# Filler products on TensorE in the gaps of the first attention heads and at the end of the preparation, on eight cores

## The chip, the cores and the metric

The kernel runs on all 8 cores of one Trainium2 chip (two dies, cores 0 to 3 and 4 to 7). The metric is the device time in microseconds of the slowest core.

## The reference

The reference computes, for a batch of 2 sequences of 1024 tokens with 128 channels, an attention block and then two layers of local attention with a gated feed-forward part. The part that matters here is the attention, with 16 heads:

```python
q = concat(q_nope, rope(q_rope)); k1 = concat(k_nope, rope(k_rope))
scores = (x @ w_imp)[..., 0]
_, idx = top_k(scores, 32); idx = sort(idx)
sel = take(x, idx); ks = sel @ w_selk; vs = sel @ w_selv
kw = x @ w_wink; vw = x @ w_winv
a1 = attn(q, k1, v1, causal); a2 = attn(q, ks, vs); a3 = attn(q, kw, vw, causal)
out = (g0 * a1 + g1 * a2 + g2 * a3) @ w_proj
```

Both parts are added to their inputs after a layer norm: `x = x + attention(layernorm(x))`, and `x = x + layers(layernorm(x))`.

## The kernel before

Four cores share a sequence. Each has 384 query tokens of its own (three tiles of 128) and the 1024 keys in front of their end. Three stages follow one another, each a block of instructions for the five engines, and no engine begins a block before all have ended the one before.

**The preparation** (`prepare`, L92 to L386) loads the inputs, normalises the tokens, and makes the latents, the values and the keys shared by all heads. On TensorE it ends with the products `values(6)` and `values(7)` (L364). ScalarE and VectorE copy these from PSUM to `V` (L291, L243). `yTh` is the normalised input, transposed and rounded; ScalarE writes it at L313.

**The attention** (`latent_attention`, L474) runs through one list, `STEPS`, on all engines: each engine walks the list and does what is its own of each step. The first heads' order is the table `RAMP` (L414), written by hand; then a table `SLOT` is repeated head by head. Most steps have a pair of PSUM banks out of a ring of three (banks 0 to 5). A step that fills a pair waits until the last one in it has been read. Bank 6 (`OUT`) gathers a head's weighted values, bank 7 (`ACC`) the projected output of all heads.

The steps of `RAMP` that are named below are these. `q u` and `k u` make head u's queries and keys (L575, L580 to L582). `qr`, `qh` and `ql` turn the queries by position (VectorE) and split them in a high and a low part (ScalarE, GpSimd); `kr`, `kh` and `kl` do this for the keys. `ynT` transposes the normalised tokens of the sequence (L645). `imp` makes their scores (L650). `top`, `cand`, `pick`, `need`, `back` and `kept` find the 32 best on VectorE with two DMA round trips. `keep` and `rank` (L672, L665, L667) turn the choice into ranks, `sel` (L677) gathers the chosen tokens, `selv` and `selk` (L682, L687) make their values and keys. `wvo` (L660) folds two weights, which ScalarE spreads in eight copies (L785). `mx u a j` is a product whose row maxima VectorE takes (L591 to L593, L872), `mt` (L598) transposes the maxima, and `S u i` is the score product of head u and key tile i (L609 to L611), whose exponential ScalarE takes (L765). `W` weights the values (L627).

**The later layers** (`later_layers`, L1049) follow.

Of the kernel before, what the change touches and what calls it, by code (L numbers as in the profile page):

```python
# [23 lines left out]
P = 128  # L24
# [14 lines left out]
BANK = 512  # L39
# [52 lines left out]
def prepare(nc, ins, K, late, ps, S):  # L92
# [3 lines left out]
    with ExitStack() as ctx:  # L96
# [56 lines left out]
        @block.sync  # L153
        def _(sp):
            for c in range(2):
                sp.dma_start(x[:, chunk(c), :], x_v[:, chunk(c), :]).then_inc(S(f"x_loaded{c}"), 16)
            for dst, src in small:
                sp.dma_start(dst, src).then_inc(S("small_loaded"), 16)
            for dst, src in first:
                sp.dma_start(dst, src).then_inc(S("first_loaded"), 16)  # L160
            for dst, src in weights:
                sp.dma_start(dst, src).then_inc(S("weights_loaded"), 16)
            sp.wait_ge(S("weights_loaded"), WEIGHTS)
# [168 lines left out]
        @block.tensor  # L332
        def _(pe):

            pe.wait_ge(S("ident_loaded"), 16)
            for t in range(KT):
                pe.wait_ge(S("y_ready"), t + 1)
                mm = pe.transpose(ps[:, t // CH, P * (t % CH):P * (t % CH + 1)], y[:, t, :], ident[:])
                if t % CH == CH - 1:
                    mm.then_inc(S("yT_full"), 1)  # L340

            pe.wait_ge(S("small_loaded"), SMALL)
            for n, w in enumerate((wdk, wdv)):
                for g in range(QUADS):
                    pe.transpose(ps[:, 6, P * n + KVL * g:P * n + KVL * (g + 1)], w[:, P * g:P * (g + 1)], ident[0:KVL, 0:KVL])
            for g in range(QUADS):
                mm = pe.transpose(ps[:, 7, QL * g:QL * (g + 1)], wqn[:, P * g:P * (g + 1)], ident[0:QL, 0:QL])
            mm.then_inc(S("weightsT"), 1)

            for t in range(KT):  # L350
                if t % CH == 0:
                    pe.wait_ge(S("yT"), t // CH + 1)
                lo, at = 0 if t >= KT - QT else QL, BANK // 2 * (t % 2)
                mm = pe.matmul(ps[:, 2 + t // 2, at + lo:at + QL + LAT], yT[:, P * t:P * (t + 1)], wlat[:, lo:QL + LAT], start=True, stop=True)
                if t % 2:
                    mm.then_inc(S("lat_full"), 1)

            def values(t):
                if t == 0:
                    pe.wait_ge(S("first_loaded"), 16 * len(first))  # L360
                    pe.wait_ge(S("wqnT"), 1)
                if t >= 2:
                    pe.wait_ge(S("v"), t - 1)
                pe.matmul(ps[:, 7 * (t % 2), :], yT[:, P * t:P * (t + 1)], wwinv[:], start=True, stop=True).then_inc(S("v_full"), 1)  # L364

            for t in range(EARLY):
                values(t)

            pe.wait_ge(S("zk"), 1)
            pe.wait_ge(S("latq_copied"), QT)  # L370
            for t in range(KT):
                mm = pe.transpose(ps[0:LAT, 1 + 4 * (t // CH), P * (t % CH):P * (t % CH + 1)], zk[:, t, :], ident[:])
                if t % CH == CH - 1:
                    mm.then_inc(S("kc_full"), 1)
            pe.wait_ge(S("zq"), 1)
            for j in range(QT):
                mm = pe.transpose(ps[0:QL, 3, P * j:P * (j + 1)], zqn[:, j, :], ident[:])
            mm.then_inc(S("nq_full"), 1)

            pe.wait_ge(S("diag"), 4)  # L380
            pe.wait_ge(S("wqnT"), 1)
            for g in range(QUADS):
                mm = pe.matmul(ps[0:QL, 2, P * g:P * (g + 1)], wqnT[:, g, :], wdk_diag[:, g, :], start=True, stop=True)
            mm.then_inc(S("abs_full"), 1)
            for t in range(EARLY, KT):
                values(t)  # L386

# [4 lines left out]
RING, OUT, ACC = 3, 6, 7  # L392
# [3 lines left out]
KEYS_AHEAD = 2  # L396
SELECTED = [3, 7, 9, 15]
AFTER = 6

# [10 lines left out]


RAMP = [  # L414
# [59 lines left out]
def latent_attention(nc, ins, K, late, ps, S, before, later):  # L474
    with ExitStack() as ctx:
# [36 lines left out]
        score, best, top = (late[n] for n in ("score", "best", "top"))  # L512
        needles, kept, keptT = (late[n] for n in ("needles", "kept", "keptT"))
# [6 lines left out]
        def pair(k):  # L520
            return ps[:, 2 * k:2 * k + 2, :]
# [17 lines left out]
        def _(sp):  # L539
            sp.dma_start(kx[QK:, :], ins["key_rows"]).then_inc(S("key_rows"), 16)  # L540
            before.clear(sp)
            each = -(-len(later) // (H - AFTER))
            for step in STEPS:
# [10 lines left out]
                for a in range(2):  # L554
                    sp.dma_start(qH[a][u % AHEAD][QK:QK + 1, :].bitcast(F32).rearrange("a (j p) -> a j p", p=P),
                                 mT[QT * a:QT * (a + 1), :].bitcast(F32)).then_inc(S(f"maxrows{u % AHEAD}"), 16)
                if u >= AFTER:

                    for dst, src in later[each * (u - AFTER):each * (u - AFTER + 1)]:
                        sp.dma_start(dst, src).then_inc(S("later_loaded"), 16)  # L560
# [3 lines left out]
        def _(pe):  # L564

            pe.matmul(ps[:, ACC, 0:NQ], ident[:], K["res"][:].rearrange("p t c -> p (t c)"), start=True, stop=False)
            for step in STEPS:
                op, u = step[0], step[1]
                b = u % AHEAD
                if step in PLACE:  # L570
                    k, n = PLACE[step]
                    wait_past(pe, free[k], n)
                    A = pair(k)
                if op == "q":
                    pe.matmul(A[:, 0, 0:NQ], wq[:, u, :], K["nqT"][:], start=True, stop=True).then_inc(full[k], 1)  # L575
                elif op == "k":
                    w = slice(QK * u, QK * u + P)
# [6 lines left out]
                elif op == "mx":  # L584
# [5 lines left out]
                    q = qH[a][b][0:QK, P * j:P * (j + 1)]  # L590
# [44 lines left out]
                elif op == "wp":  # L635
# [3 lines left out]
                    for j in range(QT):  # L639
                        mm = pe.matmul(ps[:, ACC, P * j:P * (j + 1)], tO[u % 2][:, P * j:P * (j + 1)], wp[:, u, :], start=False,  # L640
                                       stop=(u == H - 1 and j == QT - 1))
# [5 lines left out]
                elif op == "imp":  # L647
                    wait_read(pe, "ynT", 0)
                    for i in range(KT):
                        mm = pe.matmul(A[0:KT, 0, 0:P], late["wimp"][:, KT - 1 - i:2 * KT - 1 - i], late["ynT"][:, P * i:P * (i + 1)], start=(i == 0),  # L650
                                       stop=(i == KT - 1))
# [10 lines left out]
                elif op == "rank":  # L662
# [3 lines left out]
                    for i in range(KT - 1):  # L666
                        mm = pe.matmul(A[:, 0, i + 1:KT], one1[:].to_broadcast([P, P]), keptT[:, i:i + 1].to_broadcast([P, KT - 1 - i]), start=False,  # L667
                                       stop=(i == KT - 2))
# [918 lines left out]
```

## Time and profile before

| | us |
|---|---|
| Median of 3 runs | 505.35 |
| Lowest and highest | 505.14, 506.15 |
| The profiled execution | 503.91 |
| Its span on core 7, the slowest | 501.5 |
| PE busy in that span | 436.5 (87%) |
| DVE busy | 363.4 (73%) |
| ACT busy | 279.2 (56%) |
| POOL busy | 298.7 (60%) |

The span goes from a core's first instruction to its last, and the time has 2.4 us around it. Busy shares are averages over the three stages. PEclk and "granted clock" say what share of TensorE's full 2.4 GHz was granted: 1.00 is 2.4 GHz and 0.50 is 1.2 GHz.

### The profile page before, as it was taken

The page shows a single profiled execution, that of the slowest core. Times are in us where ns is not written, and L with a number is a line of the kernel's source. Part 1 is how long each engine was busy: PE and PEld are TensorE (multiplying, and loading weights), DVE is VectorE, ACT ScalarE, POOL GpSimd, SP SyncE. Part 2 cuts the span into 40 slices and gives each one's busy share as a digit, 9 for nine tenths or more (in the row PEclk, how much of TensorE's full clock was granted, in tenths as well). Part 3 has the DMA queues.
Part 4 walks back from the last instruction along what each step waited for, and adds up shares of the span by engine and source line. Part 5 has one row for each costly group of instructions (what it writes and reads, how often), then busy time and mean ns, then how long its engine had stood idle before and what let it go on. Part 6 is the DMA issues. An engine that isn't in the chain of part 4 may idle for free. (4 is left out here: it accounts for less than half of the span.)

```text
span 501.2 us, 8184 instructions; the slowest of 8 cores (496.2 to 501.5 us)
## 1 busy us (share of the span) xinstructions
PE 436.5 (87%) x2722; PEld 316.8 (63%) x2722; DVE 363.4 (73%) x712; ACT 279.2 (56%) x580; POOL 298.7 (60%) x270
## 2 busy tenths in 40 slices
PE   1784699989999999999999999999988768898796
PEld 1543578757676777766776767766765424774385
DVE  6674865788788778677778778678512399949975
ACT  2555114654674755665755745655534347887864
POOL 1320111977888888887877888889877482003211
PEclk9986555999999999999999999999999697999999
DMA  7930000000000000051000000000000120001100
GB/s 190 208 96 2 1 0 2 1 2 2 0 2 1 1 2 18 4 172 55 6 6 1 6 6 2 7 5 1 7 5 2 53 52 1 1 2 25 30 1 16
DMA packets 14251, 12.44 MB, mean 25 GB/s; under 512 B 4758, under 2 KB 11936, under 8 KB 14148
## 3 DMA queue, kind: packets, MB, share of 16 engines
q1 hardware_dynamic: 13012, 11.35, 9.1%
q10 hardware_dynamic: 1200, 0.59, 0.5%
q8 instruction: 22, 0.36, 0.3%
q14 instruction: 17, 0.14, 0.1%
HBM read 10.38 MB, written 0.20 MB: 21 GB/s over the span
## 5 line engine op out<-in xcount | busy, mean ns | idle before, releaser
L838 POOL TENSOR_TENSOR psum<-psum,pr 128x712 f32<-128x712 f32 (+1 forms) x96 | 142.2, 1481 | 12.1 <-ACT pr L765 1.7
L872 DVE TENSOR_REDUCE mneg<-ps 128x1 f32<-128x768 f32 (+2 forms) x96 | 103.0, 1086 | 38.0 <-PE ps L593 37.9
L765 ACT ACTIVATE pr<-ps 128x712 f32<-128x712 f32 (+2 forms) x128 | 88.9, 695 | 63.5 <-PE ps L611 61.3
L819 POOL TENSOR_TENSOR kLw<-kx,kHw 96x1024 fp32r<-96x1024 f32 x16 | 38.5, 2408 | 29.9 <-ACT kHw L751 22.2
L609 PE MATMUL ps<-qL,kH 96*128 96x356 f32 (+1 forms) x128 | 48.7, 381 | 2.1 <-ACT mT L756 1.0
L627 PE MATMUL ps<-pr,cN 128*32 128x356 f32 (+2 forms) x256 | 48.1, 440 | 0.0
L627 PE MATMUL ps<-pr,V 128*32 128x356 f32 (+2 forms) x256 | 48.1, 440 | 0.0
L609 PEld LDWEIGHTS ps<-qL,kH 96*128 96x128 f32 x128 | 24.4, 191 | 31.2 <-issue 26.1
L733 ACT ACTIVATE kx<-ps 32x1024 f32<-32x1024 f32 x16 | 16.3, 1017 | 45.4 <-PE ps L582 45.4
L611 PE MATMUL ps<-qH,kHw 98*128 98x356 f32 (+1 forms) x128 | 40.9, 319 | 0.0
L609 PE MATMUL ps<-qL,kHw 96*128 96x356 f32 (+1 forms) x128 | 40.7, 318 | 0.0
L611 PE MATMUL ps<-qH,kH 98*128 98x356 f32 (+1 forms) x128 | 40.7, 318 | 0.0
L610 PE MATMUL ps<-qH,kLw 96*128 96x356 f32 (+1 forms) x128 | 40.5, 316 | 0.0
L610 PE MATMUL ps<-qH,kL 96*128 96x356 f32 (+1 forms) x128 | 40.4, 316 | 0.0
L816 POOL TENSOR_TENSOR qL<-qx,qH 96x384 fp32r<-96x384 f32 x16 | 16.0, 1001 | 35.3 <-ACT qH L741 35.3
L829 POOL TENSOR_SCALAR_AFFINE_SELECT pr<-pr 128x256 f32<-128x256 f32 (+1 forms) x48 | 20.1, 420 | 20.6 <-ACT pr L765 20.6
L877 DVE TENSOR_TENSOR tO<-ps,rD 128x356 f32<-128x356 f32 x16 | 8.4, 528 | 32.0 <-ACT rD L771 32.0
L853 DVE TENSOR_TENSOR ps<-ps,cs 64x384 f32<-64x384 f32 (+1 forms) x32 | 28.5, 891 | 1.1
L1332 POOL TENSOR_TENSOR f_xb<-f_x,b 128x128 f32<-128x128 f32 x6 | 3.2, 533 | 41.9 <-DVE f_x L1418 29.6
L593 PE MATMUL ps<-causalr,identr 128*128 128x256 f32 x96 | 28.1, 292 | 0.0
L1328 POOL TENSOR_TENSOR f_turned<-f_turned,f_sines 128x512 f32<-128x512 f32 x12 | 15.5, 1300 | 20.8 <-DVE f_sines L1372 20.8
L835 POOL TENSOR_TENSOR psum<-pr 128x712 f32<-128x712 f32 x16 | 27.3, 1708 | 0.3 <-issue 0.3
(285 smaller groups left out, 1140.8 us busy)
## 6 DMA issues: line engine op xcount, KB each, us to landing
wqkv<-in_w_qkv SPq DMA_DIRECT2D x1, 1536.0 KB
f_vO<-f_vN SPq DMA_DIRECT2D x10, 128.0 KB, 2.3
wk<-in_w_wink SPq DMA_DIRECT2D x1, 768.0 KB, 10.0
wselk<-in_w_selk SPq DMA_DIRECT2D x1, 768.0 KB, 6.0
w<-in_w SPq DMA_DIRECT2D x1, 682.0 KB
wq<-in_w_q SPq DMA_DIRECT2D x1, 576.0 KB, 12.0
x<-in_x SPq DMA_DIRECT2D x2, 256.0 KB, 6.1
x<-in_x ACTq DMA_DIRECT2D x2, 256.0 KB, 7.9
```

Of the source, the lines that this page charges most:

```text
L593: pe.matmul(A[:, 1, w - 2 * P:w], K["identr"][:], K["causalr"][:], start=False, stop=True).then_inc(full[k], 1)
L609: pe.matmul(o, kH[a][kb][0:QK, keys], qL[a][b][:, lo:], start=True, stop=False)
L610: pe.matmul(o, kL[a][kb][:, keys], qH[a][b][0:QK, lo:], start=False, stop=False)
L611: mm = pe.matmul(o, kH[a][kb][:, keys], qH[a][b][:, lo:], start=False, stop=True)
L627: mm = pe.matmul(ps[row:row + 32, OUT, lo:NQ], lhsT, pr[(KT * u + i) % NPR][:, a, lo:], start=(m == 0), stop=(m == KT // 2 - 1))
L765: act.activation(pr[(KT * u + i) % NPR][:, :, lo:], pair(k)[:, :, lo:NQ], ACT.Exp).then_inc(free[k], 1)
L819: pool.tensor_tensor(kLw[u % KEYS_AHEAD][:], kx[0:QK, :], kHw[u % KEYS_AHEAD][0:QK, :].bitcast(F32), ALU.subtract).then_inc(S("kLw_done"), 1)
L829: pool.affine_select(out=d, in_=d, pattern=[[0, 2], [1, at + P - lo]], compare_op=ALU.is_ge, fill=0.0, base=lo - at, channel_multiplier=-1 ...
L835: pool.tensor_tensor(psum[u % 2][:, :, lo:], pr[KT * u % NPR][:, :, lo:], tile[:, :, lo:], ALU.add).then_inc(S("summed"), 1)
L838: pool.tensor_tensor(psum[u % 2][:, :, lo:], psum[u % 2][:, :, lo:], tile[:, :, lo:], ALU.add).then_inc(S("summed"), 1)
L853: dve.tensor_tensor(A[BOTH], A[BOTH], cos, ALU.mult).then_inc(S(name + "_terms"), 1)
L872: dve.tensor_reduce(mneg[:, QT * a + j:QT * a + j + 1], pair(k)[:, :, 0:w], AX.XY, ALU.max, negate=True).then_inc(free[k], 1)
```

## The change

At the end of the preparation TensorE waits for both halves of `yTh` and makes 8 products of 512 columns into bank 4. In `RAMP` there are six new steps `filler n count`, which only TensorE acts on; together they make 50 products of 512 columns into bank 6. Nothing reads any of these 58 products. The steps have no pair in the ring, wait for no semaphore and raise none.

```diff
             for t in range(EARLY, KT):
                 values(t)
+            pe.wait_ge(S("yTh"), 2)
+            for _ in range(PREP_FILLERS):
+                pe.matmul(ps[:, 4, :], K["yTh"][:, 0:P], K["yTh"][:, 0:BANK], start=True, stop=True)
...
+PREP_FILLERS = 8
...
-    ("qr 0",), ("q 0", 1), ("ynT 0", 2), ("imp 0", 1), ("top 0 0",), ("top 0 1",), ("top 0 2",), ("ql 0",), ("wvo 0", 0), ("k 0", 0), ("top 0 3",),
+    ("qr 0",), ("q 0", 1), ("ynT 0", 2), ("filler 0 6",), ("imp 0", 1), ("top 0 0",), ("top 0 1",), ("top 0 2",), ("ql 0",), ("wvo 0", 0), ("filler 1 16",), ("k 0", 0), ("top 0 3",),
...
-                if op == "q":
+                if op == "filler":
+
+                    for _ in range(step[2]):
+                        pe.matmul(ps[:, OUT, :], K["wkh"][:, 0:P], K["yTh"][:, 0:BANK], start=True, stop=True)
+                elif op == "q":
```

The other four stand in the third row of the table: 9 ahead of `mx 0 0 0`, 8 behind it, 3 ahead of `rank 0`, and 8 ahead of `mx 0 0 2`.

The next rows are TensorE's order in the first part of the ramp, before the change; L645 is `ynT`, L650 `imp`, L660 `wvo`, and L580 to L582 `k 0`.

```order
L645 MATMUL ps<-ident,yn 128x128 x8
L650 MATMUL ps<-ynT,wimp 8x128 x8
L660 MATMUL ps<-wproj,wdv_diag 128x128 x4
L580 MATMUL ps<-yTl,wkh 128x512
L581 MATMUL ps<-yTh,wkl 128x512
```

The same place now (the lines of the changed kernel are 8 further on, and L581 there is the filler):

```order
L653 MATMUL ps<-ident,yn 128x128 x8
L581 MATMUL ps<-yTh,wkh 128x512 x6
L658 MATMUL ps<-ynT,wimp 8x128 x8
L668 MATMUL ps<-wproj,wdv_diag 128x128 x4
L581 MATMUL ps<-yTh,wkh 128x512 x16
L588 MATMUL ps<-yTl,wkh 128x512
```

Six fillers now stand between the transposes and the scores, and 16 between `wvo` and the first keys.

The second place is TensorE's order around `keep` (L672, now L680) and `rank` (L665 and L667, now L673 and L675), in the changed kernel:

```order
L581 MATMUL ps<-yTh,wkh 128x512 x9
L599 MATMUL ps<-kH,qH 128x384
L600 MATMUL ps<-kH,qH 128x384
L601 MATMUL ps<-causalr,identr 128x256
L581 MATMUL ps<-yTh,wkh 128x512 x8
L680 MATMUL ps<-ident,kept 128x8
L581 MATMUL ps<-yTh,wkh 128x512 x3
L673 MATMUL ps<-keptT,tri 128x8
```

Nothing was taken away and no step changed its place; the three rows with x9, x8 and x3 are new here.

## Rows read from the trace of the kernel before

**Rows 1.** Spans and mean granted clock of two cores.
```profile
core 4: 496.2 us, clock 0.942
core 7: 501.5 us, clock 0.935
```
**Rows 2.** The page's tenths in 40 slices of 12.5 us.
```profile
PE   1784699989999999999999999999988768898796
...
PEclk9986555999999999999999999999999697999999
```
**Rows 3.** Core 7 by stretch: length, busy us of each engine, granted clock.
```profile
34.00:36.00 2.00, 0.08 (x1) 0.00 (x0) 1.95 (x4) 0.84 (x2) 0.00 (x0) 1.00 0.00 0
38.00:40.00 2.00, 2.00 (x9) 1.51 (x7) 1.41 (x3) 0.96 (x2) 0.00 (x0) 0.50 0.00 0
44.00:47.00 3.00, 0.64 (x6) 0.44 (x4) 2.05 (x10) 2.25 (x4) 0.00 (x0) 1.00 0.00 0
57.00:84.00 27.00, 24.79 (x99) 21.28 (x100) 19.94 (x26) 5.19 (x10) 4.30 (x3) 0.50 0.00 1
88.00:95.00 7.00, 6.44 (x37) 5.29 (x39) 5.33 (x7) 4.67 (x8) 6.59 (x4) 0.98 0.00 0
187.50:200.00 12.50, 12.50 (x89) 8.89 (x87) 10.52 (x11) 6.65 (x12) 11.05 (x9) 1.00 0.04 12
```
**Rows 4.** Timeline of core 7, PE and DVE, around the end of the preparation.
```profile
32.20 1.88 PE L364 MATMUL ps<-wwinv,yT 128*128 128x512 f32 x4
36.30 0.91 PE L566 MATMUL ps<-res,ident 128*128 128x384 f32 x2 [2.22 <-PEq L96]
...
35.28 0.69 DVE L243 COPY V<-ps 128x512 f32<-128x512 f32 x1
```
**Rows 5.** Timeline of core 7, PE: start, us, and idle time before.
```profile
38.28 1.91 PE L645 MATMUL ps<-ident,yn 128*128 128x128 f32 x8
41.64 1.91 PE L650 MATMUL ps<-ynT,wimp 128*8 128x128 f32 x16 [1.45 <-ACT ynT L775]
43.48 1.16 PE L660 MATMUL ps<-wproj,wdv_diag 128*128 128x128 f32 x8
49.60 0.79 PE L580 MATMUL ps<-yTl,wkh 128*128 128x512 f32 x1 [4.96 <-ACT wp L785]
55.10 0.66 PE L591 MATMUL ps<-kH,qH 96*128 96x384 f32 x1 [2.57 <-ACT qH L743]
56.86 0.24 PE L672 MATMUL ps<-ident,kept 8*128 8x8 f32 x1 [0.57 <-DVE kept L945]
57.80 0.57 PE L665 MATMUL ps<-keptT,tri 128*128 128x8 f32 x2 [0.70 <-DVE keptT L948]
61.21 0.72 PE L591 MATMUL ps<-kH,qH 96*128 96x448 f32 x1
62.71 0.80 PE L591 MATMUL ps<-kH,qH 96*128 96x512 f32 x1 [0.20 <-DVE kx L856]
```
**Rows 6.** The same: back-to-back products of 512 columns at either clock.
```profile
76.08 0.63 PE L581 MATMUL ps<-yTh,wkl 128*128 128x512 f32 x1
76.51 0.63 PE L582 MATMUL ps<-yTh,wkh 128*128 128x512 f32 x1
...
97.31 0.40 PE L581 MATMUL ps<-yTh,wkl 128*128 128x512 f32 x1
97.54 0.40 PE L582 MATMUL ps<-yTh,wkh 128*128 128x512 f32 x1
```
**Rows 7.** Timeline of core 7, later steps of the ramp: selk, S 0 0, kr 1.
```profile
78.21 5.21 PE L687 MATMUL ps<-selT,wselk 128*96 128x32 f32 x32
84.24 0.54 PE L609 MATMUL ps<-qL,kH 96*128 96x356 f32 x1
...
78.45 1.22 DVE L850 TENSOR_TENSOR kt<-ps,cs 32x1024 f32<-32x1024 f32 x1 [2.00 <-PE ps L582]
```
**Rows 8.** Core 6: selk on PE, and the stretch behind it.
```profile
77.26 2.89 PE L687 MATMUL ps<-selT,wselk 128*96 128x32 f32 x32
...
81.00:83.00 2.00, 2.00 (x7) 1.99 (x8) 1.97 (x3) 0.49 (x1) 0.00 (x0) 0.50 0.00 0
```

2 rows, old and new, of the table RAMP are left out of this document.

## The prediction

> **What bounds the kernel now.** I read the spans of the cores first, then the page's slices, then the stretches of the slowest core, and then the timelines. The slowest core is core 7 with 501.5 us; core 4 ends 5.3 us sooner [rows 1]. In the slices the reader sees PE at 9 from about 90 us to 350 us at a clock of 9 tenths or more, and three slices (50 to 87 us) where the clock is 5 [rows 2]. In the heads' steady part PE is busy 12.50 of 12.50 us at 1.00 [rows 3]: there TensorE is the bound, and what the first heads win in front of it is kept to the end, since the later layers only begin when the attention has ended. What may change is therefore the start of this steady part.
>
> In the ramp the clock is told by stretches [rows 3]. It is still 1.00 from 34 to 36 us, when PE is nearly idle (0.08 us busy), and 0.50 from 38 to 40 us, although PE is then busy all the time. From 44 to 47 us PE is idle for 2.36 of 3 us at 1.00; behind it the clock is 0.50, from 57 to 84 us with PE busy 24.79 of 27 us, and only around 88 us does it come back (0.98 from 88 to 95 us). So each of the two gaps is followed by a fall to 1.2 GHz. At 1.2 GHz a product of 512 columns takes 0.43 us (76.08 to 76.51), at 2.4 GHz 0.23 us (97.31 to 97.54) [rows 6].
>
> **The change, part by part.** All that is added are 58 products of 512 columns; nothing is removed or moved, no DMA is issued, and SP's and POOL's queues get nothing. The costs are lengths at 0.23 us each, as long as the clock is 1.00.
>
> *The 8 at the end of the preparation*: 8 x 0.23 = 1.8 us. The wait for `yTh` ahead of them costs nothing, as its writer is done some 8 us sooner; behind the wait there are only the fillers. `values(7)` ends at 32.20 + 1.88 = 34.1 us, so the fillers end at 35.9 us. VectorE's last copy ends at 35.28 + 0.69 = 35.97 us, and the attention starts at 36.30 us [rows 4]. The cover is VectorE's copy, and it is just long enough; without it the fillers would cost 1.8 us. I take 0, with 0 to 0.3 us as bounds. What they give: the first gap, 2.2 us, becomes one of 0.4 us, so the fall behind it goes.
>
> *The 6 behind `ynT`*: 1.4 us, in a gap of 1.45 us that ends with ScalarE's copies of `ynT` [rows 5]. With the clock at 1.00 the transposes, 1.91 us at 0.50, take 1.0 us, and `q 0` ahead of them some 0.6 us less. ScalarE's two copies then start 1.35 us sooner, being held by the two query copies ahead of them, and `imp` starts at 40.3 instead of 41.64 us. The fillers end at 40.1 us. Gain 1.35 us, bounds 0 (if this fall stays, as here on cores where it isn't in this place) and 1.6 us.
>
> *The 16 behind `wvo`*: 3.7 us in a gap of 4.96 us, which ScalarE's eight copies end [rows 5]. `wvo` ends at 43.3 us, the fillers at 47.0 us, the copies at 48.2 us; 1.2 us stay idle. Cost 0. The score chain (VectorE and two DMA round trips) has no TensorE in it and carries just the 1.35 us.
>
> *The 9 and the 8 around `mx 0 0 0`*: 2.1 and 1.8 us. `k 0` runs at 1.00 from 48.2 to 49.7 us, the 9 end at 51.8 us, and ScalarE hands the queries over at about 52.4 us (55.10 less 2.7 us, of which 1.35 us are the earlier copies and 1.35 us `k 0` at the full clock). `mx 0 0 0` ends at 53.1 us and the 8 at 54.9 us. `keep` waits for VectorE, at 56.86 - 1.35 = 55.5 us [rows 5], so this too is hidden.
>
> *The 3 ahead of `rank`* are 0.7 us in a gap of 0.70 us [rows 5]. *The 8 ahead of `mx 0 0 2`*: `rank` runs from 56.5 us; at 0.50 it takes 61.21 - 57.80 = 3.4 us, at 1.00 half of it, to 58.2 us. `mx 0 0 1` ends at 58.9 us, the 8 at 60.8 us. `mx 0 0 2` waits for VectorE's turn of the keys (`kr 0`, four instructions of 1.2 us), which ends at 62.7 - 1.35 = 61.35 us. Hidden, if the clock is 1.00.
>
> *What the clock gives behind 57 us.* From 57 to 84 us PE is busy for 24.79 us and VectorE for 19.94 us [rows 3]; at the full clock PE's part would be about 12.4 us, and VectorE then is the bound with some chains between the two. Following the steps with VectorE's own lengths: `sel` starts when the ranks are there (61.9 us) and ends 3.3 us sooner than before, `mt` follows 4.9 us sooner, `k 1` 5.6 us sooner, `kr 1` 7.0 us sooner (71.5 instead of 78.45 us [rows 7]); with `selk` at 2.6 instead of 5.21 us, `S 0 0` comes at 74.6 instead of 84.24 us, 9.6 us sooner. Thus the whole prize is 9.6 us.
>
> *Does the clock hold?* The fillers end at 60.8 us. What follows is in part thin: `sel`, `selv` and `selk` are products of 32 columns. Core 6 shows what can come of it. There `selk` took 2.89 us at the full clock, with no gap in PE's work, and the clock was 0.50 from 81 to 83 us, at 2.00 of 2.00 us busy [rows 8]. So I take it that the clock falls at one of these steps, near 66 us, on at least one core of those that end last. By then 4 to 5.6 us are won; behind the fall TensorE does the same steps at the same pace as before, and the clock comes back with the same dense `S` steps, as much sooner. I take **5.0 us**, between 3.3 us (a fall at `sel`) and 9.6 us (none).
>
> The sum against the profiled execution: 503.91 - 5.0 = 498.9 us. The median is 1.44 us over that execution, so it is **500.3 us** for the median.
>
> The Trainium skill, TensorE: Matmul & The Clock Gate, Back-to-back issue gap, gives N / 2.4 + 2.5 ns at the full clock, an estimate of 0.216 us for 512 columns. By it the 58 fillers would take 12.5 us, by the rows 13.3 us; no place's cover would turn on that. The same page's section on psum-queue depth-cycling says that short idle times between groups of products can make the clock swing even where work is plentiful. That speaks against this change, and no stretch here tests fillers against it; the place where it would cost most is rival C, whose price is worked out from rows.
>
> **The rivals.**
> *A, the clock holds throughout.* For it: from 41.64 us on `imp` and `wvo` ran at 1.00, right behind an idle gap, so that not each gap is punished [rows 5]. Against it: core 6's `selk` [rows 8]. Gain 9.6 us: 495.7 us.
> *B, the forecast*: 500.3 us.
> *C, the clock falls at `rank`, before the last fillers.* The products of `rank` have 8 columns and fewer, so TensorE is thinly used for some 2 us. If the clock is then 0.50, `rank` goes from 56.5 to 59.9 us, `mx 0 0 1` takes 1.3 us, and the 8 fillers 8 x 0.43 = 3.4 us: to 64.6 us. `mx 0 0 2` began at 62.71 us, so this core is late by 1.9 us, and slower than before: 507.2 us. It decides from the point where the fall comes before about 59 us; one late core is enough, as the slowest sets the time. Against it: 17 dense fillers and `mx` work stand right ahead of it, and the 8 right behind.
> *D, the first fall stays or the gain is lost on the slowest core.* The fillers then do not do what they are for: the cores are not in step with one another, the clock may fall in the 1.2 us that stay idle, or the preparation's end is late by 0.3 us. The gain is then between nothing and the 1.35 us of the first part: 504.0 to 505.4 us.
>
> **How the numbers follow.** A has 0.20, B 0.50, C 0.13, D 0.17. A measurement of this kernel tells a change from none above about 0.2%, which is 1 us. A and B are faster, and some 0.10 of D; 0.07 of D lies within 0.2%; C is slower. That is 0.80, 0.07 and 0.13. The range goes from A's 495.5 us to the upper end of D, 505.5 us, and leaves C out and A's far side. B's own range is 496 to 502 us.
>
> **What would show it.** In the profile after, the clock at 38 to 40 us and from 48 to 60 us should be 1.00, with no new idle time on VectorE before `keep`. `imp` should start at 40.3 us, `k 0` at 48.2 us, `mx 0 0 2` at 61.4 us. `selk` should tell B from A: 5.2 us in B, 2.6 us in A. `S 0 0` should come at 79 us in B, 74.6 us in A. C would show `mx 0 0 2` behind 64 us on a late core, with the fillers at 0.43 us. Wrong in principle I would be if the clock were 1.00 all through and `S 0 0` came no sooner, or if the steady part took longer than before.

## The result, and the profile after

The changed kernel takes 499.32 us (median of 4 runs, 498.69 to 499.76), beside 505.39 us of the kernel before (median of 4, 505.14 to 506.15). The ratio is 0.9864, with a 95% interval of 0.9839 to 0.9889: 1.4% faster, or 6.1 us. The forecast was 500.3 us, in a range of 495.5 to 505.5 us. The profiled execution of the changed kernel took 498.69 us, 5.2 us less than the one before (503.91 us), which is nearer to the 5.0 us of the forecast; the runs of either kernel differ by about 1 us. Of those 5.2 us the slowest core's span shows 4.5 us (501.5 to 497.0 us); the time around the span was 2.4 us and is 1.7 us.

The first view is that of the cores, span and mean granted clock, which answers to [rows 1]:

```profile
core 0: 494.2 us, clock 0.965
core 1: 497.0 us, clock 0.962
core 3: 496.6 us, clock 0.962
core 4: 492.2 us, clock 0.975
core 7: 496.8 us, clock 0.969
```

Core 7 went from 501.5 to 496.8 us, core 4 from 496.2 to 492.2 us, and each core's mean clock rose (core 7's from 0.935 to 0.969). The slowest core in this execution is core 1; in the other three runs it was core 3, core 4 and core 0. The page's slices on core 1, answering to [rows 2]:

```profile
PE   1798889899999999999999999999988648897796
...
PEclk9989956999999999999999999999999877999999
```

The slices of [rows 2], like the busy shares in the table above them, are those of core 3, whose span was 501.2 us (PE busy 436.5 us; on core 7 it was 435.2 us). Core 7's clock digits begin 9987555, so that the three slices at 5 are the same. Of these three one is left at 5 (62.5 to 75 us), and the next one is at 6. The stretches of core 1 show it closer (length, then PE, PE's weight loads, DVE, ACT and POOL busy, then the granted clock):

```profile
34.00:36.00 2.00, 1.63 (x8) 1.02 (x6) 1.59 (x3) 0.50 (x2) 0.00 (x0) 1.00 0.00 0
38.00:40.00 2.00, 1.81 (x11) 1.22 (x10) 1.72 (x4) 1.75 (x5) 0.00 (x0) 1.00 0.00 0
44.00:47.00 3.00, 2.60 (x12) 1.82 (x10) 0.96 (x4) 2.88 (x6) 0.00 (x0) 1.00 0.00 0
60.00:63.00 3.00, 2.47 (x19) 2.02 (x17) 2.97 (x5) 1.06 (x1) 1.01 (x1) 1.00 0.00 0
65.00:84.00 19.00, 17.68 (x68) 14.95 (x68) 11.90 (x16) 5.94 (x11) 2.93 (x3) 0.50 0.00 0
187.50:200.00 12.50, 12.50 (x86) 9.38 (x86) 9.27 (x9) 5.91 (x10) 10.01 (x11) 1.00 0.07 23
```

From 44 to 47 us PE was busy for 0.64 us before [rows 3] and is for 2.60 us now. The clock stays at 1.00 up to 63 us. From 65 to 84 us it is 0.50, though PE is busy 17.68 of 19 us. From 187.5 to 200 us PE is busy 12.50 of 12.50 us at 1.00, as before.

What the fillers did to the clock shows best where all eight cores agree. Before, each of them was at 0.50 from 48 to 50 us; now each is at 1.00 from 30 to 56 us. Here are cores 1 and 4, first before, then now:

```profile
48.00:50.00 2.00, 1.04 (x3) 0.85 (x4) 1.83 (x8) 0.89 (x2) 0.00 (x0) 0.50 0.00 0
48.00:50.00 2.00, 0.17 (x1) 0.00 (x0) 0.43 (x2) 1.77 (x3) 0.00 (x0) 0.50 0.02 5
...
30.00:56.00 26.00, 23.26 (x120) 17.07 (x118) 17.17 (x57) 13.77 (x26) 2.26 (x3) 1.00 0.03 11
30.00:56.00 26.00, 22.63 (x112) 16.50 (x112) 17.35 (x56) 12.57 (x24) 2.26 (x3) 1.00 0.03 11
```

The fall behind the first gap, though, was there on four cores only (0, 2, 3 and 7). On the other four the clock stayed at 1.00, though their first gap, 2.22 to 2.93 us, was no shorter than core 7's 2.22 us; core 1 before is one of them:

```profile
37.01 0.88 PE L566 MATMUL ps<-res,ident 128*128 128x384 f32 x2 [2.34 <-PEq L96]
...
41.00 1.91 PE L650 MATMUL ps<-ynT,wimp 128*8 128x128 f32 x16 [1.59 <-DVE qx L856]
```

There `imp` began 3.99 us behind the attention's first product already, and on core 7 5.34 us behind it.

The timeline of core 1 on PE gives the places of the fillers (start, us, then the idle time before). L389 and L581 are the fillers; L570 opens the attention; L653 and L658 are `ynT` and `imp`; L588 to L590 are `k`; L675 is `rank`, L685 `sel`, L690 `selv`, L695 `selk`, L599 to L601 `mx`, and L617 begins an `S` step.

```profile
31.84 1.88 PE L364 MATMUL ps<-wwinv,yT 128*128 128x512 f32 x4
33.16 2.42 PE L389 MATMUL ps<-yTh 128*128 128x512 f32 x8
35.95 0.88 PE L570 MATMUL ps<-res,ident 128*128 128x384 f32 x2 [0.37 <-PEq L96]
...
37.31 1.04 PE L653 MATMUL ps<-ident,yn 128*128 128x128 f32 x8
38.11 1.64 PE L581 MATMUL ps<-yTh,wkh 128*128 128x512 f32 x6
39.94 1.91 PE L658 MATMUL ps<-ynT,wimp 128*8 128x128 f32 x16 [0.19 <-DVE qx L864]
...
42.69 3.90 PE L581 MATMUL ps<-yTh,wkh 128*128 128x512 f32 x16
47.92 0.50 PE L588 MATMUL ps<-yTl,wkh 128*128 128x512 f32 x1 [1.32 <-ACT wp L793]
...
49.41 2.22 PE L581 MATMUL ps<-yTh,wkh 128*128 128x512 f32 x9
52.15 0.41 PE L599 MATMUL ps<-kH,qH 96*128 96x384 f32 x1 [0.52 <-ACT qH L751]
...
52.69 2.00 PE L581 MATMUL ps<-yTh,wkh 128*128 128x512 f32 x8
55.02 0.19 PE L680 MATMUL ps<-ident,kept 8*128 8x8 f32 x1 [0.34 <-DVE kept L953]
55.14 0.96 PE L581 MATMUL ps<-yTh,wkh 128*128 128x512 f32 x3
...
56.18 1.70 PE L675 MATMUL ps<-keptT,one 128*128 128x7 f32 x14
...
58.35 1.99 PE L581 MATMUL ps<-yTh,wkh 128*128 128x512 f32 x8
60.87 0.50 PE L599 MATMUL ps<-kH,qH 96*128 96x512 f32 x1 [0.53 <-DVE kx L864]
...
61.57 1.87 PE L685 MATMUL ps<-hot,yn 128*128 128x32 f32 x16
63.27 0.55 PE L599 MATMUL ps<-kHw,qH 96*128 96x448 f32 x1
63.62 0.57 PE L600 MATMUL ps<-kHw,qH 96*128 96x448 f32 x1
...
74.10 5.22 PE L695 MATMUL ps<-selT,wselk 128*96 128x32 f32 x32
...
80.12 0.54 PE L617 MATMUL ps<-qL,kH 96*128 96x356 f32 x1
```

The reader is to see four things. First, each group of fillers is followed by an idle time of 0.19 to 1.32 us that another engine or a queue ends, except for the 3 ahead of `rank`, which are followed by `rank` at once. From `keep` to `rank` it is 55.96 - 55.02 = 0.94 us, as it was before on core 7 (57.80 - 56.86 us [rows 5]). So on this core all of them are hidden. Second, the preparation's 8 end at 33.16 + 2.42 = 35.58 us. VectorE's copy of `V` is the cover; its row, of the same view for DVE, is

```profile
34.93 0.69 DVE L243 COPY V<-ps 128x512 f32<-128x512 f32 x1
```

It ends at 35.62 us, and the attention begins 0.33 us later. Before, on core 7, the same distance was 36.30 - 35.97 = 0.33 us [rows 4]. Third, the clock falls between 63 and 64 us: the `mx` product of 448 columns at 63.62 us is followed by the next one after 0.37 us, and that is the length of 448 columns at 1.2 GHz by the 0.43 us for 512 [rows 6]. It falls right behind `sel`, with no idle time between; the last one, 0.53 us, lies ahead of the `mx` at 60.87 us. Fourth, `selk` takes 5.22 us, as before [rows 7].

To compare cores whose loads land at other times, I count on each core from the start of the attention's first product, in us: to `imp`, to `mx 0 0 2`, to `S 0 0`, and to the last product at L609 (now L617) on `qL` and `kH`, which is called the last `S` here. Two numbers are before and now.

| core | `imp` | `mx 0 0 2` | `S 0 0` | last `S` | length of the last 8 fillers |
|---|---|---|---|---|---|
| 0 | 4.85, 3.99 | 27.5, 25.6 | 49.0, 42.9 | 346.1, 340.0 | 3.37 |
| 1 | 3.99, 3.99 | 25.1, 24.9 | 46.6, 44.2 | 344.1, 341.8 | 1.99 |
| 2 | 5.52, 3.99 | 26.6, 24.7 | 48.1, 44.0 | 345.2, 341.3 | 2.00 |
| 3 | 4.98, 4.00 | 27.5, 24.9 | 49.0, 44.4 | 346.2, 341.5 | 2.00 |
| 4 | 3.98, 3.99 | 25.1, 25.4 | 46.7, 38.9 | 343.7, 337.0 | 3.41 |
| 5 | 3.99, 3.99 | 25.0, 25.8 | 46.5, 42.9 | 343.6, 340.0 | 3.42 |
| 6 | 3.99, 3.99 | 25.1, 24.8 | 44.1, 43.1 | 344.3, 340.3 | 2.00 |
| 7 | 5.34, 3.99 | 26.4, 25.7 | 47.9, 39.1 | 345.4, 339.5 | 3.51 |

Up to `S 0 0` the cores win from 1.0 us (core 6, whose `selk` ran at the full clock before and does not now) to 8.9 us (core 7), and up to the last `S` from 2.3 us (core 1) to 6.7 us (core 4). On core 1, which sets the time now, nearly all of its 2.4 us come behind `mx 0 0 2`: up to there it wins 0.15 us, and `sel` takes 1.87 us instead of 3.46 us.

The two cores that win the most up to `S 0 0` went another way than core 1. The PE timeline of core 4:

```profile
55.87 1.70 PE L675 MATMUL ps<-keptT,one 128*128 128x7 f32 x14
...
58.04 3.41 PE L581 MATMUL ps<-yTh,wkh 128*128 128x512 f32 x8
61.25 0.59 PE L599 MATMUL ps<-kH,qH 96*128 96x512 f32 x1
...
62.04 1.86 PE L685 MATMUL ps<-hot,yn 128*128 128x32 f32 x16
...
71.21 2.83 PE L695 MATMUL ps<-selT,wselk 128*96 128x32 f32 x32
```

Here the 8 fillers behind `rank` took 3.41 us instead of 1.99 us, and `mx 0 0 2` followed them with no idle time: they were not hidden. The clock came back at their end, and `selk` took 2.83 us. It went alike on half of the cores: these are the rows of the same 8 fillers on cores 0 and 5, and core 7's took 3.51 us.

```profile
57.12 3.37 PE L581 MATMUL ps<-yTh,wkh 128*128 128x512 f32 x8
57.43 3.42 PE L581 MATMUL ps<-yTh,wkh 128*128 128x512 f32 x8
```

On these four cores `mx 0 0 2` came 25.4 to 25.8 us behind the attention's start, on the other four 24.7 to 24.9 us; on cores 4 and 5 it came 0.3 and 0.8 us later than before. On cores 0 and 5 the clock fell again near 67 us, so that `selk` took 5.21 us there. Core 4's stretches behind the fillers:

```profile
63.00:76.00 13.00, 10.76 (x76) 8.72 (x75) 11.63 (x17) 4.19 (x8) 2.99 (x3) 1.00 0.01 1
76.00:84.00 8.00, 7.01 (x37) 6.07 (x38) 5.91 (x9) 5.62 (x8) 5.65 (x3) 1.00 0.00 0
```

So core 4 has the clock at 1.00 throughout the rest of the ramp. Core 7 had it so up to 76 us, and then it fell once more:

```profile
60.00:63.00 3.00, 3.00 (x9) 2.32 (x8) 2.93 (x5) 0.94 (x1) 0.00 (x0) 0.50 0.00 0
65.00:76.00 11.00, 8.92 (x65) 7.28 (x64) 9.69 (x15) 4.02 (x8) 2.50 (x3) 1.00 0.01 2
77.00:83.00 6.00, 6.00 (x20) 5.40 (x19) 2.98 (x3) 2.50 (x4) 3.29 (x2) 0.50 0.00 0
```

It lost there a part of its 8.9 us. From `S 0 0` to the fifth `S` step it took 85.18 - 76.23 = 8.95 us, where it took 91.66 - 84.24 = 7.42 us before: 1.5 us. As much again was lost near the end of the attention. These are core 7's stretches there, first now, then before:

```profile
357.00:360.00 3.00, 1.45 (x9) 1.18 (x10) 1.94 (x2) 0.27 (x1) 2.50 (x2) 1.00 0.00 0
360.00:363.00 3.00, 3.00 (x16) 1.46 (x15) 0.00 (x0) 0.76 (x1) 1.29 (x2) 0.51 0.05 1
...
364.00:366.00 2.00, 0.45 (x4) 0.41 (x4) 1.37 (x2) 0.07 (x1) 1.86 (x2) 1.00 0.00 0
366.00:369.00 3.00, 3.00 (x26) 2.19 (x24) 0.00 (x0) 1.31 (x3) 1.17 (x3) 1.00 0.00 1
```

The idle time of about 1.55 us is there in both, but only now does the clock fall behind it. From the `S` step at 359.21 us to the second one after it, at 363.39 us, it took 4.18 us, and 368.37 - 365.65 = 2.72 us before. Core 4 fell at the same place (0.50 from 356 to 358 us), and so did core 6 before the change (0.52 from 364 to 367 us), but not since. So from its first `S` product to its last core 7 now takes 376.7 - 76.2 = 300.5 us, where it took 381.7 - 84.2 = 297.5 us before. With an attention that starts 0.9 us later (37.16 us), core 7 ends 4.7 us sooner, not 8.

### The profile page after: what moved, and what is told of

The parts are those of the page before. It is cut to its first block and busy times, and to the rows that moved or that the text cites. A ratio compares the mean times of both kernels' runs of the same rounds, so it can differ in the third digit from the quotient of the medians.

```text
span 497.0 us, 8300 instructions; the slowest of 8 cores (492.2 to 497.0 us)
## 1 busy us (share of the span) xinstructions
PE 439.0 (88%) x2780; PEld 318.9 (64%) x2780; DVE 364.2 (73%) x712; ACT 279.5 (56%) x580; POOL 298.5 (60%) x270
## 5 line engine op out<-in xcount | busy, mean ns | idle before, releaser
L617 PE MATMUL ps<-qL,kH 96*128 96x356 f32 (+1 forms) x128 | 48.8, 381 | 2.1 <-ACT mT L764 1.0
L635 PE MATMUL ps<-pr,V 128*32 128x356 f32 (+2 forms) x256 | 48.1, 440 | 0.0
L617 PEld LDWEIGHTS ps<-qL,kH 96*128 96x128 f32 x128 | 24.4, 191 | 31.2 <-issue 26.1
L741 ACT ACTIVATE kx<-ps 32x1024 f32<-32x1024 f32 x16 | 16.3, 1019 | 44.2 <-PE ps L590 44.2
L617 PE MATMUL ps<-qL,kHw 96*128 96x356 f32 (+1 forms) x128 | 40.7, 318 | 0.0
L601 PE MATMUL ps<-causalr,identr 128*128 128x256 f32 x96 | 27.7, 288 | 0.0
```

What stands on the lines that cost most here:

```text
L601: pe.matmul(A[:, 1, w - 2 * P:w], K["identr"][:], K["causalr"][:], start=False, stop=True).then_inc(full[k], 1)
L617: pe.matmul(o, kH[a][kb][0:QK, keys], qL[a][b][:, lo:], start=True, stop=False)
L635: mm = pe.matmul(ps[row:row + 32, OUT, lo:NQ], lhsT, pr[(KT * u + i) % NPR][:, a, lo:], start=(m == 0), stop=(m == KT // 2 - 1))
```

## The experiments

No kernel was run beside the two. So all that is said of the cause here is read from two traces of eight cores each; nothing was undone or doubled by itself. That the fillers kept the clock up to 56 us is shown by them: the two programs differ in nothing else, and all eight cores changed alike. What decides the falls behind it is not shown. What that leaves open:

- How much each of the seven groups of fillers gives. Kernels with only the preparation's 8, only the 16, or all but the last 8 would tell. The last 8 are of most interest, as they weren't hidden on cores 0, 4, 5 and 7. The preparation's 8 had a fall to take away on four cores only.
- Whether the thin steps (products of 32 columns and fewer) themselves bring about the falls from 57 us on. On core 4 the clock held through the same `sel`, `selv` and `selk`. A kernel with fillers between `sel` and `selv` and behind `selk` would tell this from a fall that comes in any case. It would also show if core 1 can have the 4.8 us by which core 4's attention is shorter (337.0 against 341.8 us).
- Whether bank 6, the operands or the length of a filler play any part. Nothing in the rows points to it.

## Why the prediction was right, step by step

**The bound.** That the win in the ramp is kept was right on most cores. On core 1 it is 377.7 - 80.1 = 297.6 us from the first `S` product to the last, and 381.1 - 83.6 = 297.5 us before. On cores 4 and 7 this part took longer than before (298.1 against 297.0 us, 300.5 against 297.5 us), which the prediction named as a sign of being wrong; the rows put it down to the late fall on both and, on core 7, the one from 76 us on as well. These two did not set the time of this execution.

**The preparation's 8 at no cost.** Right: 0.33 us between VectorE's copy and the attention's start before and after. A first gap of 2.2 us (2.34 us on core 1 itself) became one of 0.37 us, and the clock is 1.00 at 38 to 40 us. On core 1 it had been 1.00 there before too; the fall was taken away on cores 0, 2, 3 and 7.

**The 6 and the scores.** Right in place and size for core 7, from which it was worked out: from the attention's first product to `imp` it was 5.34 us and is 3.99 us, 1.35 us less. The cores that had no first fall win nothing here, as the prediction's lower bound allowed for; core 1 is one of them. So this term adds nothing on the core that now sets the time.

**The 16, the 9 and the 8.** Right: behind them 1.32, 0.52 and 0.34 us stay idle, where 1.2, 0.6 and 0.6 us were worked out. Counted from the attention's start, `k 0` comes at 47.92 - 35.95 = 11.97 us, where 48.2 - 36.3 = 11.9 us was forecast.

**The last 8.** Right on cores 1, 2, 3 and 6, where 0.5 us stay idle behind them. On cores 0, 4, 5 and 7 the step failed: the fillers ran at 0.50 and took 3.37 to 3.51 us, and nothing was left of their cover. This is the place of rival C, and half of its mechanism. The clock fell right behind `rank` and not in it: on core 4 `rank` kept its 1.70 us of the full clock, so that most of the price was not paid. C had `mx 0 0 2` later by 1.9 us; the most that the rows show is 0.8 us, on core 5. The clock then came back before `sel`, on all four. They have the four shortest times to `S 0 0`, two of them by little (42.9 us, beside core 6's 43.1 us). Whether the slow fillers brought the clock back is not shown.

**Does the clock hold?** The forecast, B, was that it falls at one of the thin steps on at least one late core, near 66 us. On core 1 it falls between 63 and 64 us, behind `sel`, with TensorE at work throughout; that is some 2 us nearer to the attention's start than was forecast. Rival A's course, the full clock throughout `selk`, was seen on cores 4 and 7 behind their slow fillers, and these two did not set the time: the slowest was core 1. B's `S 0 0` was put at 79 us, A's at 74.6 us, for an attention that starts at 36.3 us. That is 42.7 and 38.3 us from its start, where the table has 42.9 to 44.4 us on six cores and 38.9 and 39.1 us on cores 4 and 7.

**The size.** 5.0 us were forecast, the medians show 6.1 us, the profiled executions 5.2 us. That 5.0 and 5.2 us are so near is in part luck. The forecast was for core 7's attention, and its 5.0 us were a choice between 3.3 us for a fall at `sel` and 9.6 us for none. Core 1 fell at `sel`, and its attention up to the last `S` is 345.4 - 341.8 = 3.6 us shorter than core 7's was before: about the lower bound, and not 5.0 us. The steps up to there came as worked out: `sel` was to start 61.9 - 36.3 = 25.6 us behind the attention's start and does so after 61.57 - 35.95 = 25.62 us. It ends 3.6 us sooner than on core 7 before (63.44 - 35.95 = 27.49 us against 63.95 + 3.46 - 36.30 = 31.11 us), where 3.3 us were put. The rest of the 5.2 us is no part of the sum: the attention starts 0.35 us sooner on the slowest core, what follows it takes 0.5 us less, and the time around the span is 0.7 us less. Counted on core 1 alone, the attention wins 2.3 us only, as it had no first fall to lose, and 1.1 us more come from its earlier start (37.01 to 35.95 us). The start of the attention moves by up to 2.6 us either way between the two profiled executions (core 4 from 33.3 to 35.8 us, core 6 from 36.7 to 34.1 us), so the rest, and the one microsecond between 5 and 6, can't be given to a cause. Two small slips of the prediction changed nothing: it calls the lower end of its range, 495.5 us, A's, whose sum is 495.7 us, and `selk` at the full clock takes 2.83 us (cores 4 and 7), not 2.6 us.

**The length of a product, and short idle times.** The Trainium skill, TensorE: Matmul & The Clock Gate, Back-to-back issue gap, gave an estimate of 0.216 us for 512 columns. The 16 fillers took 3.90 us by the row, end of the last one's pipeline included; less the tail of the last product (0.40 - 0.23 = 0.17 us [rows 6]) that is 3.73 us, or 0.233 us each. The trace decides, and it says 0.23 us. The warning of the Trainium skill, in the section on psum-queue depth-cycling of the same page, that short idle times can make the clock swing, was not what these traces show up to 56 us: on core 1 idle times of 0.37, 0.19, 1.32, 0.52 and 0.34 us left the clock at 1.00, and no core was below it. What the falls behind that have to do with the short idle times or with the thin products, the rows don't tell apart.

## What to carry to other kernels

Where TensorE waits for others ahead of a part that it bounds, products into a bank that nobody reads kept its clock here, at no cost as long as they ended before what was waited for. Work out each group's length at both clocks: the last 8 were hidden at 1.00 (1.99 us) and not at 0.50 (3.41 us). Look first on which cores the fall is at all; four of the eight had none behind the first gap, and won nothing from its removal. A busy share near 1 does not say that the clock is held: core 1 fell with PE at work, behind `sel`. And compare the same core before and after, as well as the slowest with the slowest: the time is that of the core whose falls came in the worst place.

## What the runs showed of the hardware that was not expected

The same program, instruction for instruction alike on eight cores, had its clock fall at different places. On cores 0, 4, 5 and 7 it fell between 56 and 60 us, right behind `rank`, within or just ahead of the dense fillers. On cores 1, 2, 3 and 6 it fell between 61 and 64 us, at the end of `sel` or behind it, on core 6 behind `selv`. On cores 4 and 7 it fell once more, at 355 and 360 us, just behind an idle time that the other cores and the kernel before have too. So a place in the program does not settle it. Nor does the core: core 4, the fastest in this execution with a mean clock of 0.975, was the slowest of another run with 0.962 (497.8 us). The dense fillers at 0.50 on core 4 took 1.4 us more (3.41 against 1.99 us) and were followed by 1.00 for the whole of the thin steps, which run there at 1.86 and 2.83 us (`sel`, `selk`), against 5.22 us for `selk` on core 1. On cores 0 and 5 the clock came back as well, but fell again before `selk` (5.21 us). Whether the one brought about the other was not tried.
